# 32-expert stages: routing weights laid over the partitions by DMA, routing chain issued between the steps of the shared expert

### What does this kernel compute?

```python
def _L1_ffn_ref(hidden_states, gate_w, wg, wu, wd, sg, su, sd):
    HID, N_EXP, F_EXP, TOP_K, F_SH = 256, 32, 96, 6, 192
    ...
    scores = jax.nn.sigmoid(x @ gate_w)
    topk_w, topk_i = jax.lax.top_k(scores, TOP_K)
    topk_w = topk_w / (jnp.sum(topk_w, axis=-1, keepdims=True) + 1e-20)
    combine = jnp.sum(jax.nn.one_hot(topk_i, N_EXP, dtype=topk_w.dtype) * topk_w[..., None], axis=1)
    g = jnp.einsum('td,edf->tef', x, wg)
    u = jnp.einsum('td,edf->tef', x, wu)
    act = jax.nn.silu(g) * u
    routed = jnp.einsum('tef,efd,te->td', act, wd, combine)
    shared = jax.nn.silu(hidden_states @ sg) * (hidden_states @ su) @ sd
    return routed + shared
...
    x = x + 0.5 * _L1_ffn_ref(_layernorm(x, axis=-1), ...)
    x = x + _L1_attn_ref(_layernorm(x, axis=-1), ...)
    x = x + 0.5 * _L1_ffn_ref(_layernorm(x, axis=-1), ...)
```

### Which lines change?

The class `Lanes` writes the routing weights, expert by expert, to DRAM, and fills for each step a tile of 128 x 512 in SBUF, in which each row holds the weights of that row's expert: two DMAs a step, each repeating one DRAM row of 2 KB over partitions. Six such tiles take turns; a tile is filled again once VectorE has used it. The second multiplication of VectorE reads this tile instead of the matmul's result in PSUM. The matmul C, `sel` and the three bf16 parts are gone. The weights are turned as f32 by TensorE in steps 5 and 6 of the shared expert, copied out by ScalarE in steps 6 and 7, stored, and the first six tiles are loaded in the same block. Of the routing chain only the maxima and two comparisons stay ahead of the shared expert; the rest is issued two or three instructions a step in its steps 0 to 4.

```diff
     def vector(self, dve):
...
         dve.wait_ge(self.s_first, 2)
...
         for t in range(NT):
             nc.vector.max(out=self.top[:, t * 8:(t + 1) * 8], in_=self.by_tile(self.p)[:, t, :]).then_inc(self.s_max, 1)
         dve.wait_ge(self.s_max, NT)
         kth = self.top[:, :].rearrange("p (t c) -> p t c", c=8)[:, :, K - 1:K].to_broadcast([P, NT, E])
-
...
+        link(dve, self.s_dve, self.n, nc.vector.tensor_tensor(self.by_tile(self.e), self.by_tile(self.p), kth, ALU.is_gt))
+        link(dve, self.s_dve, self.n, nc.vector.tensor_tensor(self.by_tile(self.e2), self.by_tile(self.p), kth, ALU.is_equal))
+
+    def vector_beside(self, dve, step):
+
+        nc, K = self.nc, self.K
+
+        def chain(instruction):
+            link(dve, self.s_dve, self.n, instruction)
...
+        if step == 0:
+            chain(nc.vector.tensor_reduce(self.small[0][:, :], self.by_tile(self.e), AX, ALU.add))
+            chain(nc.vector.tensor_scalar(self.small[1][:, :], self.small[0][:, :], -1.0, float(K), ALU.mult, ALU.add))
+        if step == 1:
+            chain(nc.vector.tensor_tensor_scan(self.first[:, :], self.first[:, :], self.e2[:, :], 0.0, ALU.mult, ALU.add))
+            chain(nc.vector.tensor_tensor(self.by_tile(self.first), self.by_tile(self.first), self.over(self.small[1]), ALU.is_le))
+        if step == 2:
+            chain(nc.vector.tensor_tensor(self.e2[:, :], self.e2[:, :], self.first[:, :], ALU.mult))
+            chain(nc.vector.tensor_tensor(self.e[:, :], self.e[:, :], self.e2[:, :], ALU.add))
+        if step == 3:
+            chain(nc.vector.tensor_tensor(self.e[:, :], self.e[:, :], self.p[:, :], ALU.mult))
+            chain(nc.vector.tensor_reduce(self.small[0][:, :], self.by_tile(self.e), AX, ALU.add))
+        if step == 4:
+            chain(nc.vector.tensor_scalar(self.small[1][:, :], self.small[0][:, :], 1e-20, None, ALU.add))
+            chain(nc.vector.reciprocal(self.small[2][:, :], self.small[1][:, :]))
+            nc.vector.tensor_tensor(self.by_tile(self.e), self.by_tile(self.e), self.over(self.small[2]), ALU.mult)\
+                .then_inc(self.s_parts, 1)
+
+
+class Lanes:
+
+
+    RING = 6
...
+        self.rows = nc.dram_tensor(s.name + "_weight_rows", (E * T,), F32, kind="Internal").ap()
+        self.tiles = [s.sb(f"lanes{j}", [P, 512]) for j in range(self.RING)]
...
+    def load(self, sp, ffn, i, n):
+
+        slot, b, c = ffn.steps[n % ffn.N]
+        group = n // ffn.N * ffn.two + slot
+        for e in range(self.PER):
+            first, end = max(e * self.F, c * P) - c * P, min((e + 1) * self.F, (c + 1) * P) - c * P
+            if first < end:
+                at = i * (ffn.two * self.PER * T) + ((group * self.PER + e) * T + b * 512)
+                sp.dma_start(self.tiles[n % self.RING][first:end, :],
+                             self.rows[bass.ds(at, 512)].rearrange("(o t) -> o t", o=1).to_broadcast([end - first, 512]))\
+                    .then_inc(self.s_tile[n % self.RING], 16)
+
+    def full(self, ffn, i, n):
+        return i * (32 * ffn.N // self.RING) + 32 * (n // self.RING + 1)
...
+class Spread(Part):
+
+
+    def __init__(self, nc, M, s, route, lanes, ffn):
+        self.nc, self.M, self.of, self.lanes, self.ffn = nc, M, route, lanes, ffn
+        self.wT = s.sb("weights_T", [route.E, T])
+        self.psR = [s.ps(f"R{n}") for n in range(2)]
+        self.s_tr, self.s_wT = s.sem("weights_turned"), s.sem("weights_T")
+
+    def vector_beside(self, dve, step):
+        self.of.vector_beside(dve, step)
+
+    def tensor_beside(self, pe, step):
+        if step not in (5, 6):
             return
-        chain(nc.vector.tensor_tensor(self.e[:, :], self.e[:, :], self.p[:, :], ALU.mult))
-        chain(nc.vector.tensor_reduce(self.small[0][:, :], self.by_tile(self.e), AX, ALU.add))
-        chain(nc.vector.tensor_scalar(self.small[1][:, :], self.small[0][:, :], 1e-20, None, ALU.add))
-        chain(nc.vector.reciprocal(self.small[2][:, :], self.small[1][:, :]))
-        chain(nc.vector.tensor_tensor(self.by_tile(self.e), self.by_tile(self.e), self.over(self.small[2]), ALU.mult))
...
-        chain(nc.vector.tensor_copy(self.parts[:, :, 0:E], self.by_tile(self.e)))
-        chain(nc.vector.tensor_tensor(self.by_tile(self.e2), self.by_tile(self.e), self.parts[:, :, 0:E], ALU.subtract))
-        chain(nc.vector.tensor_copy(self.parts[:, :, E:2 * E], self.by_tile(self.e2)))
-        chain(nc.vector.tensor_tensor(self.by_tile(self.e), self.by_tile(self.e2), self.parts[:, :, E:2 * E], ALU.subtract))
-        nc.vector.tensor_copy(self.parts[:, :, 2 * E:3 * E], self.by_tile(self.e)).then_inc(self.s_parts, 1)
-
-
-class Spread(Part):
-
-
-    def __init__(self, nc, M, s, route):
-        self.nc, self.M, self.of = nc, M, route
-        self.psR = [s.ps(f"R{n}", (P, 1024), BF16) for n in range(2)]
-        self.s_tr = s.sem("parts_T")
-
-    def tensor(self, pe):
-        E = self.of.E
-        pe.wait_ge(self.of.s_parts, 1)
-        for t in range(NT):
-            last = self.nc.tensor.transpose(self.psR[t // 8][0:3 * E, t % 8 * P:(t % 8 + 1) * P], self.of.parts[:, t, :],
-                                            self.M["ident16"][:, :])
...
-
-    def scalar(self, act):
-        for n in range(2):
-            act.wait_ge(self.s_tr, n + 1)
-            self.nc.scalar.activation(self.of.route[:, n * 1024:(n + 1) * 1024], self.psR[n][0:3 * self.of.E, :], ACT.Copy)
+        for g in range(2 * (step - 5), 2 * (step - 4)):
+            if g == 0:
+                pe.wait_ge(self.of.s_parts, 1)
+            if g >= 2:
+                pe.wait_ge(self.s_wT, g - 1)
+            for t in range(4):
+                last = self.nc.tensor.transpose(self.psR[g % 2][0:self.of.E, t * P:(t + 1) * P],
+                                                self.of.by_tile(self.of.e)[:, 4 * g + t, :], self.M["ident"][:, :])
+            last.then_inc(self.s_tr, 1)
+
+    def scalar_beside(self, act, step):
+        if step not in (6, 7):
+            return
+        for g in range(2 * (step - 6), 2 * (step - 5)):
+            act.wait_ge(self.s_tr, g + 1)
+            self.nc.scalar.activation(self.wT[:, g * 512:(g + 1) * 512], self.psR[g % 2][0:self.of.E, :], ACT.Copy)\
+                .then_inc(self.s_wT, 1)
+
+    def sync(self, sp):
+        lanes = self.lanes
+        sp.wait_ge(self.s_wT, 4)
+        sp.dma_start(lanes.rows.rearrange("(e t) -> e t", t=T), self.wT[:, :]).then_inc(lanes.s_rows, 16)
+        sp.wait_ge(lanes.s_rows, 16)
+        for n in range(lanes.RING):
+            lanes.load(sp, self.ffn, 0, n)
...
-        if rounds > 1:
-            with sp.Fori(0, rounds - 1) as i:
-                for j in range(two):
-
+        raw, NW, two, rounds, load, N, lanes = self.raw, self.NW, self.two, self.rounds, self.load, self.N, self.lanes
+        if rounds == 1:
+            return
+        with sp.Fori(0, rounds - 1) as i:
+            for n in range(N):
+                sp.wait_ge(self.s_h, i * N + (n + 3))
+                lanes.load(sp, self, i, n + lanes.RING)
+                if n % (N // two) == 2:
+                    j = n // (N // two)
                     sp.wait_ge(self.s_wlo, i * (NW * two) + NW * (j + 1))
                     load(sp, raw[j], i * two + (two + j), self.s_raw[j])
+        for n in range(N - lanes.RING):
+            sp.wait_ge(self.s_h, (rounds - 1) * N + (n + 3))
+            lanes.load(sp, self, rounds - 1, n + lanes.RING)
...
                 nc.scalar.activation(hr[j][0][0:k, :], hf[j][0:k, :], ACT.Copy).then_inc(self.s_hhi, 1)
+                if self.beside:
+                    self.beside.scalar_beside(act, n)
...
                 if w == 1:
                     pe.wait_ge(self.s_h, i * N + (n + 1))
-                    if lanes:
-                        nc.tensor.matmul(psC[j][0:k, :],
-                                         lanes[0][:, bass.ds(i * (two * NF) + ((n // N * two + slot) * NF + c * P), P)],
-                                         lanes[1][:, toks], start=True, stop=True)
...
             down(rounds - 1, n)
+            if self.beside:
+                self.beside.tensor_beside(pe, n)
...
                     nc.vector.tensor_tensor(sg[j][0:k, :], psU[j][0:k, :], sg[j][0:k, :], ALU.mult)\
                         .then_inc(self.s_mul, 1)
                     dve.wait_ge(self.s_mul, i * N + (n + 1))
-                    nc.vector.tensor_tensor(hf[j][0:k, :], psC[j][0:k, :], sg[j][0:k, :], ALU.mult)\
+                    dve.wait_ge(lanes.s_tile[n % lanes.RING], lanes.full(self, i, n))
+                    nc.vector.tensor_tensor(hf[j][0:k, :], lanes.tiles[n % lanes.RING][0:k, :], sg[j][0:k, :], ALU.mult)\
                         .then_inc(self.s_h, 1)
...
                     .then_inc(self.s_hlo, 1)
+                if self.beside:
+                    self.beside.vector_beside(dve, n)
...
-def select_columns(nc, M, s):
-
-    made = s.sem("select")
-
-    def work(pool):
```

(83 more changed lines are left out.)

### What does the profiler show before the change?

The page is one execution under the profiler, slowest core; times in us unless marked ns, Lnnn a source line. Parts: engine busy times, 40 slices in busy tenths (PEclk is TensorE's granted clock), DMA queues, the critical chain, the costliest instruction groups (busy, mean ns, idle before and its releaser), DMA issues. The chain is left out here.

```text
span 3122.3 us, 46570 instructions
## 1 busy us (share of the span) xinstructions
PE 2802.5 (90%) x14336; PEld 1959.9 (63%) x14336; DVE 2013.1 (64%) x3589; ACT 1360.0 (44%) x3252; POOL 1388.1 (44%) x1438
## 2 busy tenths in 40 slices
PE   5996499999999998599759999988999995999998
PEld 2664267677677776266437888865455543788887
DVE  5322699899899998522265556564888876455554
ACT  2221356556566654222132222234988883222222
POOL 3332277677677766233222112105888882121210
PEclk8998699999999998699879999987999997999999
DMA  6112200000000000511211100000000001110000
GB/s 227 43 44 73 34 14 1 15 14 14 2 14 14 14 1 10 192 43 43 72 44 31 31 15 15 0 16 1 1 1 1 0 1 39 31 31 15 15 0 27
DMA packets 113038, 93.58 MB, mean 30 GB/s; under 512 B 58589, under 2 KB 100094, under 8 KB 112838
## 3 DMA queue, kind: packets, MB, share of 16 engines
q1 hardware_dynamic: 101126, 68.29, 7.4%
q0 software_dynamic: 7488, 18.63, 2.0%
q10 hardware_dynamic: 4224, 4.19, 0.4%
HBM read 76.39 MB, written 16.53 MB: 30 GB/s over the span
## 5 line engine op out<-in xcount | busy, mean ns | idle before, releaser
L1459 POOL TENSOR_TENSOR atm_probs_lo<-atm_probs,atm_probs_hi 128x512 fp32r<-128x512 f32 x256 | 329.5, 1310 | 77.4 <-ACT atm_probs_hi L1579 77.1
L553 ACT ACTIVATE f_e_h_hi<-f_e_h 128x512 fp32r<-128x512 f32 x192 | 121.4, 632 | 528.8 <-DVE f_e_h L645 528.8
L515 POOL TENSOR_TENSOR f_e_g_hi<-f_e_raw_g,zero 128x768 fp32r<-128x768 f32 x16 | 23.6, 1473 | 630.8 <-PE f6x_O L76 268.6
L2089 POOL TENSOR_TENSOR ssmm_mix<-ssmm_decay,ssmm_cb 128x512 f32<-128x512 f32 x128 | 189.7, 1482 | 190.1 <-DVE ssmm_decay L2350 177.0
L652 DVE TENSOR_TENSOR f_e_h_lo<-f_e_h,f_e_h_hi 128x512 fp32r<-128x512 f32 x192 | 160.2, 835 | 161.6 <-ACT f_e_h_hi L553 161.6
L2327 DVE SCALAR_TENSOR_TENSOR ssmm_conv<-ssmm_padded,ssm_conv_w_x,ssmm_conv 128x512 f32<-128x512 f32 x198 | 210.1, 1061 | 48.3 <-ACT ssmm_conv L2259 46.0
L1626 DVE TENSOR_REDUCE atm_row_max<-atm_S 128x1 f32<-128x512 f32 x256 | 168.3, 677 | 19.8 <-PE atm_S L1500 19.4
L1578 ACT ACTIVATE atm_probs<-atm_T 128x512 f32<-128x512 f32 x256 | 154.2, 602 | 45.5 <-PE atm_T L1519 44.4
L1579 ACT ACTIVATE atm_probs_hi<-atm_T 128x512 fp32r<-128x512 f32 x256 | 155.4, 607 | 0.0
L2350 DVE TENSOR_TENSOR_SCAN ssmm_decay<-ssmm_ps_decay,head_delta 128x512 f32<-128x512 f32 x128 | 154.9, 1210 | 0.0
L2196 PEld LDWEIGHTS ssmm_ps_y<-ssmm_xdt,ssmm_mix 128*128 128x128 f32 x1024 | 127.3, 195 | 33.2 <-issue 33.1
(11 more groups left out here) (678 smaller groups left out, 8922.0 us busy)
## 6 DMA issues: line engine op xcount, KB each, us to landing
f_w_g<-in_L_ffn_w_dram SPq DMA_DIRECT2D x16, 512.0 KB, 8.6
f_w_u<-in_L_ffn_w_dram SPq DMA_DIRECT2D x16, 512.0 KB, 9.2
f_w_d<-in_L_ffn_w_dram SPq DMA_DIRECT2D x16, 512.0 KB, 10.0
f_e_raw_g<-in_L_ffn_wg_dram SPq DMA_DIRECT2D x32, 192.0 KB, 2.7
f_e_raw_u<-in_L_ffn_wu_dram SPq DMA_DIRECT2D x32, 192.0 KB, 3.6
f_e_raw_d<-in_L_ffn_wd_dram SPq DMA_DIRECT2D x16, 384.0 KB, 4.3
ssmn_back<-f_y_rows SPq DMA_DIRECT2D x8, 512.0 KB, 6.1
f4n_back<-f_y_rows SPq DMA_DIRECT2D x8, 512.0 KB, 6.5
```

The source lines that it names most:

```text
L1459: nc.gpsimd.tensor_tensor(pr[j][1][:, :], pT[j][:, :], pr[j][0][:, :], ALU.subtract)\
L2089: nc.gpsimd.tensor_tensor(mt[j][:, :, :], lt[j][:, :, :], cb[j][:, :].unsqueeze(1).to_broadcast([P, HG, P]), ALU.mult)\
```

### How fast was the old version?

| | before |
|---|---|
| device time, median of 3 runs (lowest to highest) | 3127.2 us (3124.67 to 3127.61) |
| profiled execution: its own time | 3123.98 us |
| profiled execution: span in the profile | 3122.3 us |
| mean granted TensorE clock | 0.939 |
| TensorE busy | 2802.5 us (90%) |
| VectorE busy | 2013.1 us (64%) |
| ScalarE busy | 1360.0 us (44%) |
| GpSimd busy | 1388.1 us (44%) |
| DMA | 93.58 MB, mean 30 GB/s |

### Did it help?

The edit saved 0.98% of the run time.

The changed kernel takes 3092.35 us (median of 4 runs, 3091.86 to 3103.74), the kernel before 3127.4 us beside it: the ratio is 0.9902, with a 95% interval from 0.9887 to 0.9916, so 35 us less.

The account below looks back on a forecast made before the run. TensorE was taken to set the pace where the change acts; 44 us for C, less 15 coming back, plus 14 from the routing blocks make 43 us less: 3084 us, 8 times in 10 between 3062 and 3112.

Parts of the forecast that it names:

- The matmul of the weights, C: Expert steps: TensorE runs almost without a gap, so dropping this matmul saves 0.23 us a step, 44 us over 192 steps.
- What comes back in the experts: Expert stages: the weight multiplication, now reading SBUF alone, is held up beside GpSimd's weight splitting; 15 us lost.
- 1 us for each of 14 stretches: Stretches with GpSimd's weight splitting: estimated 1 us more for each of some 14, 15 us in the sum.
- TensorE's 8.1 us of waits in stage f4: Stage f4: TensorE already waits 8.1 us for VectorE's chain, so its slack in the splitting stretches is used up.
- The routing block: Routing block: shared expert starts about 16 us earlier, less 5 and 4 us; 7 us net, 14 for both stages.
- TensorE's idle 17.5 us ahead of the shared expert: Block m: TensorE idle while VectorE routes; three short steps stay ahead, so the shared expert starts about 16 us earlier.
- 5 us off for VectorE in the first steps: Shared expert, steps 0 to 4: the rest of the routing chain makes VectorE the limit; 5 us back.
- 4 us off for store, reload and the issue of twelve DMAs: End of the routing block: store, reload and the issue of twelve DMAs take 4 us back.
- The tiles do not arrive in time: Expert steps, strongest way to the other side: at 5.0 us a step instead of 4.43, about 3220 us; slower 0.07.
- `sel`: Making it ran beside other work, so its removal counts for nothing.

### Why the prediction came near, and where its steps missed

The forecast was 3084 us, 43 less than before; measured were 3092.35, 35 less. The main cause of the gain is C, the small matmul that laid the routing weights over the rows in each step and that TensorE no longer makes: without it a step takes 4.18 instead of 4.43 us. In the profiled executions, 32 us apart, the stages that were changed gave 27 us (47.5 for C, less 26 that came back in the experts, and 5 in the routing blocks), and 5 us are luck with the clock in a part that was not changed. The terms one by one:

**The matmul of the weights, C: forecast 44 us, found 47.5.** The prediction read that in the experts TensorE's matmuls follow each other almost without a gap, so that C's slot of 0.23 us a step is on the path. The regular step fell from 4.43 to 4.18 us, 0.25 for each of 190 distances between steps. That this is the cause two runs show: with a matmul of C's shape put back into the changed kernel it took 3137.35 us, slower than the kernel before, and with C alone taken out of the kernel before, it took 3094.14 us against 3124.24 beside it.

**What comes back in the experts: forecast 15 us, found 26.** Right was the place: the multiplication by the weight now reads both operands from SBUF, and where GpSimd splits the next weights it takes up to 2.31 us instead of 0.69. With GpSimd's splitting cut to one column, but for the first of a stage, the long cases beside it vanished, and the experts were 27 us shorter over both stages, with all tiles still loaded; with a PSUM operand in the tile's place they were 16 us shorter. The step that missed is the size, 1 us for each of 14 stretches. It priced the multiplication alone. But in a step shortened by 0.25 us the subtraction that makes the low part of the product, slow beside the splitting already, makes TensorE wait longer. What both stages' experts take above 190 regular steps was 16.6 us before and 42.8 after; in the kernel before without C, where VectorE's work is what it was, it was 25.6, and in the changed kernel with the PSUM operand 26.8. So about 9 us come from the shorter step and 16 from the SBUF operand (42.8 less 26.8).

Part of both, and more than half of the first, is the clock, which the sum left out: where a later round of the experts' loop begins, TensorE waits 2.8 us for the subtraction after the change (2.1 before), and behind that wait the granted clock fell to 0.50, for 3 to 7 us, in all six such places of the two stages; before the change it stayed at 1.00 in all six. In the kernel before without C it fell in four of six; the first five steps of the round took 22.5 to 22.6 us there, against 21.0 where it stayed. After the change they took 22.8 to 24.2 us, and in the changed kernel with its first tile loads behind the barrier 21.7, the one time that the clock stayed. From these times I estimate 6 of the 9 us and 10 of the 26 us for the clock. The forecast took TensorE's 8.1 us of waits in stage f4 as a sign that the splitting had used up its slack. Most of it is not the splitting: 6.2 us are the three waits at the starts of rounds, and 5.0 us of these stayed with the splitting gone.

The Trainium skill, in "SBUF — State Buffer", section "Who interferes with whom", says that a VectorE instruction with two SBUF inputs contends with a GpSimd instruction that reads SBUF, that the order of issue decides which of the two is blocked, and that DMA never contends with a compute engine. The traces agree on all three: 0.67 us with a PSUM operand beside 1.47 without, VectorE instructions that end 0.55 us after the GpSimd instruction that began before them, and 0.69 us with the tiles coming in and the splitting gone.

**The routing block: forecast 7 us a stage, found 3.7 and 1.6.** TensorE's idle 17.5 us ahead of the shared expert shrank as forecast (16 us): U of the shared expert starts 16.6 us earlier in stage f4. The forecast took 5 us off for VectorE in the first steps; from the first U to the last down matmul it took 41.8 us instead of 36.2, so 5.6, with TensorE idle for 3.1 us at step 2; in stage f6 it took 43.5, so 7.2. It took 4 us off for store, reload and the issue of twelve DMAs at the block's end; there the step failed. The barrier waited until SyncE had issued all twelve (6.2 us after a store of 2.6 us), TensorE's gap grew from 2.9 to 9.4 us, and then it ran at a granted clock of 0.52, so that the first silu product of stage f4 was 1.6 us further behind the first G matmul than before (5.0 against 3.4 us). That clock was not in the sum. In stage f6 the clock was 0.50 and this distance 2.2 us more. So the seam took 7 to 8 us a stage instead of 4. With the wait for the store and the first loads moved behind the barrier, the two routing blocks were 16 us and the kernel 21 us shorter, 3071.66 us. Of the 16 us, 13.4 are the gap, 2.7 us again. The clock fell to 0.50 behind that gap too, which it had not done behind the 2.9 us of the kernel before in the same stage; the runs don't show why.

**The interleaving** alone is worth 10 us: with the chain ahead of the shared expert again the kernel took 3102.19 us.

**The tiles do not arrive in time** was the way to the other side. They landed in 2.0 to 2.9 us at the median and 4.3 at most, while between issue and use lay 24 us at the median and 13 at the least; VectorE did not wait for them. The extra 51 MB of traffic cost nothing that the traces show.

**`sel`** was taken to run beside other work. Its 11.6 us of GpSimd are gone, and stage f4 reached its first routing maximum 0.2 us earlier.

**Not in the forecast at all:** the stretch between the stages, with the untouched attention, was 5.4 us shorter in the profile, by a granted clock of 0.95 instead of 0.85 in the 70 us from 40 us after the attention's start. Over the eight profiled kernels the time from the experts' last silu multiplication in f4 to the first maximum of f6 lay between 523 and 535 us with nearly the same code. This came to the forecast's help and is no gain of the change. Single executions of the same kernel differ by about as much, so that a difference of 10 us in whole times is best checked against the stage's own rows, as the 16 us of the PSUM operand, which the medians showed as 8.

### What carries over to other kernels?

Where TensorE's matmuls follow each other without a gap, even a small matmul costs its whole slot; what takes its place on another engine must be priced with the slack that the shorter step leaves, and with who else reads SBUF at that time. Moving an operand from PSUM to SBUF changed a VectorE operation of the same 0.69 us into one that waits for GpSimd. Loads for the next block that are issued ahead of a barrier hold the barrier back until the last is issued: here they belong behind it. And idle time of TensorE can be paid twice: where the clock fell behind a wait of 2.3 us, five steps took 1.5 us more than where it stayed.

### What did the runs show of the hardware?

- The granted clock fell after short gaps in one place and not in another. Each kernel has six places where a later round of the experts' loop begins with a wait of TensorE:

| kernel | wait, us | clock fell to 0.50 in | first five steps of the round, clock fell / stayed, us |
|---|---|---|---|
| changed, splitting cut to one column | 1.6 to 1.7 | 0 of 6 | none / 20.3 to 20.4 |
| before | 2.0 to 2.1 | 0 of 6 | none / 21.9 to 22.0 |
| before, C taken out | 2.3 | 4 of 6 | 22.5 to 22.6 / 21.0 |
| changed, PSUM operand | 2.3 | 4 of 6 | 22.5 to 22.6 / 20.9 to 21.0 |
| changed, a matmul put back | 2.5 | 2 of 6 | 24.0 / 22.5 |
| changed, first loads behind the barrier | 2.7 to 2.8 | 5 of 6 | 22.7 to 24.2 / 21.7 |
| changed, routing chain ahead again | 2.7 to 2.8 | 5 of 6 | 22.7 to 24.2 / 21.7 |
| changed | 2.7 to 2.8 | 6 of 6 | 22.8 to 24.2 / none |

  The same wait went either way in one kernel, and a fall cost 1.0 to 2.5 us. The three windows behind one wait of the changed kernel (granted clock third from the end; 0.50 is the lower level, 1.2 GHz):

```profile
1869.00:1871.00 2.00, 0.99 (x4) 0.99 (x5) 1.97 (x3) 0.23 (x1) 2.00 (x2) 0.57 0.37 130
1871.00:1873.00 2.00, 2.00 (x11) 2.00 (x10) 1.14 (x2) 0.63 (x1) 2.00 (x2) 0.50 0.00 1
1873.00:1875.00 2.00, 2.00 (x6) 1.52 (x6) 1.34 (x1) 0.00 (x0) 2.00 (x2) 0.50 0.35 131
```

- A DMA that repeats one DRAM row of 2 KB over up to 96 partitions was as quick as others of its size: 192 KB in 2.8 us at the median, where the same size of expert weights landed in 3.2 to 3.7 us.
- An instruction of VectorE with both inputs in SBUF that began beside one of GpSimd's splitting ended 0.55 us after it, five times in a row in one burst, and lasted 1.06 to 1.62 us instead of 0.69. GpSimd pays for the contention too: the same instruction took 1.47 us in one burst and 1.92 in another, and the subtraction of the splitting 1.84 or 2.30.
